# Regrouping the turned queries of a cross-attention and FFN kernel through a scratch in memory

**Trace summary.** The page is one execution under the profiler, slowest core; times in us unless marked ns, Lnnn a source line. Parts: engine busy times, 40 slices in busy tenths (PEclk is TensorE's granted clock), DMA queues, the critical chain, the costliest instruction groups (busy, mean ns, idle before and its releaser), DMA issues.

```text
span 1365.3 us, 19504 instructions
## 1 busy us (share of the span) xinstructions
PE 1236.2 (91%) x6224; PEld 634.0 (46%) x6224; DVE 816.8 (60%) x1424; ACT 629.1 (46%) x1122; POOL 292.3 (21%) x403
## 2 busy tenths in 40 slices
PE   2475799999999999999999999999999999999998
PEld 1233354544545454544545454454545445454543
DVE  4354466666666666666656666665666666665532
ACT  2142545545454545545444554545455454545332
POOL 4031212213121321313122221312122131212100
PEclk9987899999999999999999999999999999999999
DMA  9804032332424232332414233242323324141000
GB/s 216 146 18 101 23 89 67 98 81 80 99 71 99 73 95 69 99 80 87 98 57 103 72 94 75 87 100 74 94 67 101 78 84 96 64 100 48 9 31 31
DMA packets 82117, 111.16 MB, mean 81 GB/s; under 512 B 19936, under 2 KB 31200, under 8 KB 82016
## 3 DMA queue, kind: packets, MB, share of 16 engines
q1 hardware_dynamic: 78752, 106.77, 29.2%
q0 software_dynamic: 3264, 3.15, 2.4%
HBM read 34.87 MB, written 16.78 MB: 38 GB/s over the span
## 4 chain that ended last, share of the span: by engine, by line
PE 54%; SPq 21%; issue 10%; DVE 8%; DMA 4%; ACT 1%; POOL 1%; DVEq 0%; POOLq 0%; ACTq 0%
PE bank L579 13%; SPq L159 12%; PE bank L555 9%; PE bank L563 8%; PE bank L528 6%; SPq L165 5%; PE bank L505 4%; PE bank L492 4%; PE bank L471 4%; PE bank L509 4%; DMA qT<-xT_lo 3%; SPq L173 3%; DVE negmax L697 2%; DVE act_raw L748 1%; DVE neg_rcp L713 1%
## 5 line engine op out<-in xcount | busy, mean ns | idle before, releaser
L697 DVE TENSOR_REDUCE negmax<-bank 128x4 f32<-128x512 f32 x256 | 175.5, 689 | 189.6 <-PE bank L471 188.3
L359 ACT ACTIVATE gate<-bank 128x512 bf16<-128x512 f32 x256 | 152.2, 595 | 289.0 <-PE bank L555 288.9
L563 PE MATMUL bank<-xqT,wg 128*128 128x512 bf16 x1024 | 263.0, 379 | 3.8 <-DVE act_raw L748 2.4
L555 PE MATMUL bank<-xqT,wg 128*128 128x512 bf16 x1024 | 264.1, 380 | 0.0
L579 PE MATMUL bank<-wl,act_raw 128*128 128x512 fp8e4 x1024 | 255.3, 386 | 0.0
L325 ACT ACTIVATE probs<-bank 128x512 f32<-128x512 f32 x256 | 144.0, 592 | 203.8 <-PE bank L492 128.4
L748 DVE TENSOR_TENSOR act_raw<-bank,gate 128x512 fp8e4<-128x512 f32 x256 | 174.8, 683 | 41.5 <-PE bank L563 34.1
L251 POOL TENSOR_TENSOR attn_lo<-attn,attn_hi 128x512 fp32r<-128x512 f32 x64 | 81.9, 1280 | 536.9 <-ACT attn_hi L339 536.9
L471 PE MATMUL bank<-kbd,xT_hi 128*128 128x512 f32 x256 | 143.5, 561 | 18.1 <-DVE negmax L697 16.6
L563 PEld LDWEIGHTS bank<-xqT,wg 128*128 128x128 fp8e4 x1024 | 98.1, 98 | 130.2 <-DVE act_raw L748 13.7
L579 PEld LDWEIGHTS bank<-wl,act_raw 128*128 128x128 fp8e4 x1024 | 90.7, 99 | 121.2 <-issue 33.1
(11 more groups left out here) (60 smaller groups left out, 1435.0 us busy)
## 6 DMA issues: line engine op xcount, KB each, us to landing
qT<-xT_hi SPq DMA_DIRECT2D x512, 64.0 KB, 2.0
x_t<-in_x SPq DMA_DIRECT2D x64, 256.0 KB, 2.8
qT<-xT_lo SPq DMA_DIRECT2D x256, 64.0 KB, 2.0
kbd<-kT SPq DMA_DIRECT2D x256, 64.0 KB, 2.0
out<-out_t SPq DMA_DIRECT2D x64, 256.0 KB, 2.1
ctx_t<-in_ctx SPq DMA_DIRECT2D x16, 256.0 KB, 3.0
wg<-in_L_ffn_w_gating POOLq DMA_DIRECT2D x8, 256.0 KB, 16.6
act_raw<-in_L_xattn_Wc SPq DMA_DIRECT2D x1, 1024.0 KB, 7.4
```

Source lines behind the costliest of these rows:

```text
L359: nc.scalar.activation(gate[t % 2][:], g_bank[t % 2][:], ACT.Gelu_apprx_tanh).then_inc(gelu_done, 1)
L555: mm = nc.tensor.matmul(g_bank[m % 2][:], wg8[:, 0, c, m * P:(m + 1) * P], xqT[q % 2][:, c, :], start=(c == 0), stop=(c == KC - 1))
L563: mm = nc.tensor.matmul(f_bank[m % 2][:], wg8[:, 1, c, m * P:(m + 1) * P], xqT[q % 2][:, c, :], start=(c == 0), stop=(c == KC - 1))
L697: nc.vector.tensor_reduce(negmax[s % 2][:].rearrange("p (j g) -> p g j", j=J)[:, g, :], b[:].rearrange("p (j t) -> p j t", j=J), AX.X, ALU ...
```

**Starting point.**

| | us |
|---|---|
| time, median of 3 runs | 1364.46 (1360.27 to 1365.5) |
| profiled execution, time | 1367.13 |
| profiled execution, span | 1365.3 |
| TensorE busy | 1236.2 (91%) |
| VectorE busy | 816.8 (60%) |
| ScalarE busy | 629.1 (46%) |
| TensorE busy from 40 to 100 us (60 us) | 37.91, granted clock 0.89 |
| TensorE busy from 100 to 135 us (35 us) | 19.37, granted clock 0.78 |
| TensorE busy from 600 to 682 us (82 us) | 78.89, granted clock 1.00 |
| DMA engines, mean busy share of the SyncE queue | 29.2% |

**Computes.**

```python
# x: (64, 128, 512), ctx: (64, 128, 128); 16 heads of 32 in 4 groups
def attn(q, k, v, Wc, bc):
    qh = q.reshape(b, s, 4, 4, 32).transpose(0, 2, 3, 1, 4)
    kh = k.reshape(b, s, 4, 32).transpose(0, 2, 1, 3)          # vh likewise
    scores = jnp.einsum('bghsd,bgtd->bghst', qh, kh) / sqrt(32)
    out = jnp.einsum('bghst,bgtd->bghsd', softmax(scores), vh)
    return merge_heads(out) @ Wc.T + bc

def ffn(x, w_gating, w_linear):                                # e4m3 inputs
    return qdot(gelu(qdot(x, w_gating[0])) * qdot(x, w_gating[1]), w_linear)

x = x + attn(layernorm(x), ctx, ctx, Wc, bc)
x = x + ffn(layernorm(x), w_gating, w_linear)
```

**Modification.** The turned queries no longer go from SBUF to SBUF in twelve transfers. The high part of a tile is stored whole to a scratch in memory, and so is the low part; two transfers bring the high part back into its two places in qT, and one brings back the low part. The queue waits for a store to land before it issues the transfer back. VectorE waits for the store of the low part instead of for its copies. The moved values, and the order of VectorE's work, are the same.

```diff
+    hi_scratch = nc.dram_tensor("hi_scratch", [R, P, D], F32, kind="Internal").ap()
+    lo_scratch = nc.dram_tensor("lo_scratch", [R, P, D], F32, kind="Internal").ap()
...
             def queries_hi(s):
                 sp.wait_ge(qhi_done, s + 1)
                 if s >= R:
                     sp.wait_ge(sc_done, G * (s - R) + G)
-                for j in range(J):
-                    for r in (0, 2):
-                        sp.dma_start(qT[s % R][r * HD:(r + 1) * HD, j].rearrange("d g t -> d (g t)").bitcast(F32),
-                                     xT_hi[s % R][j * HD:(j + 1) * HD, :].bitcast(F32)).then_inc(qhi_in[s % R], 16)
+                sp.dma_start(hi_scratch[s % R], xT_hi[s % R][:].bitcast(F32)).then_inc(qhi_out[s % R], 16)
 
             def queries_lo(s):
                 sp.wait_ge(qlo_done, s + 1)
-                for j in range(J):
-                    sp.dma_start(qT[s % R][HD:2 * HD, j].rearrange("d g t -> d (g t)").bitcast(F32),
-                                 xT_lo[j * HD:(j + 1) * HD, :].bitcast(F32)).then_inc(qlo_in, 16)
+                if s >= R:
+                    sp.wait_ge(sc_done, G * (s - R) + G)
+                sp.dma_start(lo_scratch[s % R], xT_lo[:].bitcast(F32)).then_inc(qlo_out, 16)
+
+            def queries_hi_back(s):
+                sp.wait_ge(qhi_out[s % R], 16 * (s // R + 1))
+                for r in (0, 2):
+                    sp.dma_start(qT[s % R][r * HD:(r + 1) * HD].rearrange("d j g t -> d j (g t)").bitcast(F32),
+                                 hi_scratch[s % R].rearrange("(j d) c -> d j c", j=J)).then_inc(qhi_in[s % R], 16)
+
+            def queries_lo_back(s):
+                sp.wait_ge(qlo_out, 16 * (s + 1))
+                sp.dma_start(qT[s % R][HD:2 * HD].rearrange("d j g t -> d j (g t)").bitcast(F32),
+                             lo_scratch[s % R].rearrange("(j d) c -> d j c", j=J)).then_inc(qlo_in[s % R], 16)
...
                         if m in (3, 6, 9, 12):
                             queries_lo(a + m // 3 - 1)
+                            queries_hi_back(a + m // 3 - 1)
+                        if m in (5, 8, 11):
+                            queries_lo_back(a + m // 3 - 1)
                         if m in (3, 6, 12):
                             keys_spread(a + {3: 0, 6: 1, 12: 2}[m])
                         if m == 13:
+                            queries_lo_back(a + 3)
                             maxima(a)
...
-                    pe.wait_ge(qhi_in[i], 16 * 2 * J * (s // R + 1))
-                    pe.wait_ge(qlo_in, 16 * J * (s + 1))
+                    pe.wait_ge(qhi_in[i], 16 * 2 * (s // R + 1))
+                    pe.wait_ge(qlo_in[i], 16 * (s // R + 1))
...
             def queries_lo(s):
                 dve.wait_ge(qhi_done, s + 1)
                 if s >= 1:
-                    dve.wait_ge(qlo_in, 16 * J * s)
+                    dve.wait_ge(qlo_out, 16 * s)
```

More of the change, by code:

```diff
@@ L112, in build @@
         qhi_in = [sem(f"qhi_in{i}") for i in range(R)]
-        qlo_in = sem("qlo_in")
+        qlo_in = [sem(f"qlo_in{i}") for i in range(R)]
+        qhi_out = [sem(f"qhi_out{i}") for i in range(R)]
+        qlo_out = sem("qlo_out")
         kshi_done, kslo_done, kt_done, kT_done = map(sem, ("kshi_done", "kslo_done", "kt_done", "kT_done"))
```

**Estimate beforehand.** It took TensorE to set the pace mid-run, with VectorE's wait bare only in the first 190 us. First quad 5, second 8 and later quads 5 us summed to 18 us less: 1347 us, range 1331 to 1363.

**Outcome.** Faster: a run takes 2.6% less time than it did.

The kernel with the change takes 1327.76 us (median; 1325.58 to 1331.14) against 1364.55 us before, a ratio of 0.974 with a 95% interval of 0.971 to 0.977: 36.8 us less. The prediction said 18 us less.

What follows compares the result with a forecast made beforehand.

Steps and rivals of the forecast that it cites:

- In the middle the change acts off the path: Mid-run, TensorE sets the pace, busy 78.9 of 82 us; twelve or so later quads gain half of 0.81 us each, 5 us.
- 0.81 us of TensorE in a quad: Mid-run, VectorE's 2.70 us wait for the last low copy reaches TensorE only as 0.81 us before one projection.
- VectorE waits for the low store alone.: At VectorE's next subtraction: it no longer waits for four low issues behind eight high ones, a 2.70 us wait mid-run.
- Some 5 us in the first quad.: First quad, where loads of weights still stretch every landing: the change saves some 5 us.
- the way to a slower kernel: The queue's new store wait holds up key transfers and later tiles: about 1378 us; slower by over 0.5% had chance 0.08.
- Second quad, 8 us.: Second quad, where TensorE isn't full and the wait is bare: three stalled tiles x 2.8 = 8 us saved.
- 2.8 us for each of three stalled tiles: Second quad: net saving a tile, 4.3 us of queue time less the added wait for the high store.
- 5 x 0.62 = 3.1 us: SyncE queue, each tile: seven of twelve query issues go, those left priced at 0.62 us each.
- 1.5 us each: Queue's added wait for a high store: about 2.1 us, less 0.6 us for the low store issued meanwhile.
- Read-backs should land like a 256 KB load, 2.8 us.: Transfers back from scratch into qT: land in 2.8 us, and scores start late enough for that.

**Why the prediction was right in direction and wrong about the middle of the run.**

The main cause of the 36.8 us is that the SyncE queue, which issues all transfers but the FFN's weights, in program order, was itself the full resource for most of an up half. Before, a tile cost it sixteen issues, twelve for queries and four for keys, at 0.62 us each. Sixty of them stood ahead of the small transfer that TensorE waits for at the start of the scores, the maxima of a quad's first tile: 38.9 us back to back, from 801.93 to 840.79 us, in an up half that ran from 796.16 to 840.19 us. The change takes seven issues a tile away.

By stretches of the profiled executions, which differ by 41.5 us, fourteen down halves gave 22.5 us and the second quad 13.4 us. Neither is VectorE's shorter wait: with a second low buffer in the kernel before, which takes that wait away and keeps all transfers, the down halves took 486.4 us against 476.8 us before, and the second quad 69.2 us against 69.3 us. With the kernel before and only the maxima sent ahead of four key copies, the down halves took 455.0 us, where the change has 454.2 us, and the whole kernel 1348.67 us. With the change and seven dummy issues a tile added, the second quad was back at 68.7 us and the down halves at 466.7 us; the whole took 1360.83 us, but 11.4 us of what it lost lie in the first quad, which ended later than even before the change, so the nearness to the old total is partly luck. The 7.5 us of the up halves are VectorE's shorter wait: these halves took 616.0 us with the second low buffer and 615.7 us with the dummies.

- "In the middle the change acts off the path", worth 5 us over the later quads. This is the step that failed. The middle gave 30.0 us: 7.5 us in fourteen up halves and 22.5 us in fourteen down halves. The prediction followed the queue's time only to VectorE's wait for the low copies, and from there to 0.81 us of TensorE in a quad. It didn't ask what else stood in the same queue behind the queries. The page of before had a hint of it: its chain of waits gave 21% of the span to the queue and 8% to VectorE, and the prediction left that line out.
- "VectorE waits for the low store alone." True, and by itself worth nothing in all: with a second low buffer and the twelve transfers kept, VectorE's wait fell from 97.3 to 0.4 us and the kernel took 1366.64 us, 1.0035 of before. The up halves gained 7.1 us and the down halves lost 9.6 us, because the maxima were as late as ever. With the second low buffer and the maxima sent early, the kernel took 1338.81 us, 9.9 us less than with the early maxima alone: the up halves' gain counts only when the queue lets it.
- The clock was no term of the sum at all. In six down halves of before the granted clock read 0.95, and TensorE was busy for 32.7 us in each, against 31.1 us in the other eight: 6 x 1.6, some 10 us of the 22.5 us. The rest, some 13 us, is time in which TensorE stood idle for the late maxima, beyond the 0.95 us in a half that stay after the change. Behind one gap of 1.96 us the clock granted from 844.19 to 848.19 us was 0.70, part of that stretch at 1.2 GHz and part at 2.4 GHz. The Trainium skill, in "TensorE: Matmul & The Clock Gate" (HAM oscillation), tells of waits on a transfer that put TensorE to half clock. The trace agrees in kind, though the waits told of there are longer than the one measured here. Nor does a gap settle it: with the maxima held back in the kernel after, gaps of the same 1.76 us were followed by a lower clock in one period and not in another.
- "Some 5 us in the first quad." Missed in sign: the second quad's first transfer came 2.1 us later than before. With the second low buffer and no scratch it came 2.7 us sooner, so the shorter wait of VectorE was worth something there, and what the scratch adds took more than that back. While the weights were loading, the queue waited 25.9 us in four waits for stores of high halves. The second tile's store was issued at 30.75 us and its read-back at 42.22 us, and the keys stood behind it, from 43.04 us against 39.64 us before. This is the mechanism that the prediction priced as the way to a slower kernel. The granted clock from 40 to 100 us was lower too, 0.69 against 0.89, and no run parts the two.
- "Second quad, 8 us." The mechanism, queue time off a path that nothing hides, was right, and the term too small: 13.4 us. It counted 2.8 us for each of three stalled tiles. Measured, the queue came to the first three tiles 10.1 us apart before and 5.5 to 5.9 us apart after. The five issues that are left took 1.9 to 2.6 us a tile and not 5 x 0.62 = 3.1 us, and the waits for the high stores were 4.6 us for four tiles, 1.2 us and not 1.5 us each. From the first query transfer to the issue of the first maxima it took 38.9 us before and 23.6 us after. The early maxima alone brought nothing here: with only their order changed the second quad took 70.5 us.
- "Read-backs should land like a 256 KB load, 2.8 us." They took longer, 3.8 us for the high half and 3.2 us for the low. In the middle of the run this cost nothing: the first score of a down half followed without a gap.

The Trainium skill, in "Perfetto Trace Analysis" (What "DMA-bound" means), counts a kernel as DMA-bound also when the issuing engine's own track is solid transfers. The trace agrees for the up halves: issues stood back to back at 0.62 us from 801.93 to 840.79 us, while over the span the sixteen DMA engines were at 29.2% for this queue, and the change made the kernel faster though it raised that share to 35.4%.

Open stays why the clock falls after some gaps and not after others of equal length, and how the first quad would go if the scratch were kept and the queue had no wait for the store; neither was tried.

**What to carry to other kernels.**

When one queue issues nearly every transfer, add up its issues against the stretch they must fit in, and look at what stands last in it: that small transfer pays for all before it. Then count what follows a late start on TensorE, which may be a lower clock as well as the gap. Sending the urgent transfer earlier needs no change of data or buffers: here it brought 14.4 us, two fifths of what the whole change did.

**What the runs showed of the hardware that was not expected.**

- A 256 KB store of 128 rows to memory issued in 0.34 us in the median (0.32 to 0.58 us) and a 256 KB read-back in 0.43 us, while a 64 KB copy inside SBUF took 0.62 us and a 64 KB store to memory 0.47 us. The time of an issue didn't follow the bytes.
- A releaser named in a row can be the wrong one of several. At the first score matmul of a quad before the change the profile named VectorE's act_raw, finished 0.87 us earlier (841.96 against 842.83 us). The start moved with the maxima: sent earlier, they left no gap ahead of that matmul, and held back in the kernel after they opened one of 1.76 us.
